# State-space layers: the order of VectorE's scans and products, and where ScalarE's copies and SiLUs stand

### What does this kernel compute?

```python
def _selective_scan(u, delta, A, Bm, Cm, D):
    def step(h, inp):
        u_t, d_t, b_t, c_t = inp
        dA = jnp.exp(d_t[:, :, None] * A)
        h = dA * h + (d_t * u_t)[:, :, None] * b_t[:, None, :]
        y = jnp.einsum('bds,bs->bd', h, c_t)
        return (h, y)
    ...
    return ys.transpose(1, 0, 2) + u * D

def _mamba_layer(x, in_w, cw, cb, xp_w, dtw, dtb, A_log, D, ow):
    xi, z = jnp.split(jnp.einsum('bld,ed->ble', x, in_w), 2, axis=-1)
    xc = silu(causal_conv(xi, cw) + cb)                       # 4 taps, by channel
    dt, Bm, Cm = jnp.split(jnp.einsum('bld,ed->ble', xc, xp_w), [DT_RANK, DT_RANK + D_STATE], axis=-1)
    delta = softplus(jnp.einsum('blr,dr->bld', dt, dtw) + dtb)
    y = _selective_scan(xc, delta, -jnp.exp(A_log), Bm, Cm, D)
    return jnp.einsum('bld,od->blo', y * silu(z), ow)
```

### What does the change do?

VectorE takes four units as scan, scan, scan, product, product, scan, product, where it took each scan with its product. The first unit's product stays with GpSimd. Side work of VectorE (gate, delta, du, taps, mix, add) keeps its group or moves within a unit or so. On TensorE the four `xi` of the next pass come ahead of the four `z`, all of them at one place, and `dt` comes in two pairs. On ScalarE the copies get other places, the two SiLUs stand directly behind each other after unit 11 (they stood after units 10 and 15), Exp and Ln of the softplus stand after units 19 and 21 (16 and 17 before), two units apart.

```diff
@@ -961,9 +961,11 @@
         for K in range(PASSES):
             if 0 < K < PASSES - 1:
                 order += [("out", K - 1, i) for i in range(2)]
+            if K + 1 < PASSES:
+                order += [("xi", K + 1, i) for i in range(4)]
             order += [("z", K, i) for i in range(4)]
             if K + 1 < PASSES:
-                order += [("xi", K + 1, i) for i in range(4)] + [("xp", K + 1, i) for i in range(2)] + [("dt", K + 1, i) for i in range(4)]
+                order += [("xp", K + 1, i) for i in range(2)] + [("dt", K + 1, i) for i in range(4)]
         step = {what: n for n, what in enumerate(order)}
         bank = lambda *what: aside[:, step[what] % 2, :]
 
@@ -1159,20 +1161,21 @@
                         if 0 < K < PASSES - 1:
                             output(K - 1, 0)
                             output(K - 1, 1)
-                    if p == 2:
+                    if p == 2 and following:
+                        for i in range(4):
+                            xi(K + 1, i)
+                    if p == 5:
                         for i in range(4):
                             z(K, i)
-                    if p == 5 and K == PASSES - 1:
+                    if p == 9 and K == PASSES - 1:
                         output_rows(0)
                         output_rows(1)
-                    if following and 4 <= p < 8:
-                        xi(K + 1, p - 4)
                     if following and p == 10:
                         xp(K + 1, 0)
                         xp(K + 1, 1)
-                    if following and p == 11:
-                        for i in range(4):
-                            dt(K + 1, i)
+                    if following and p in (11, 13):
+                        dt(K + 1, p - 11)
+                        dt(K + 1, p - 10)
                     if p == 17:
                         pass_over(K, 1)
             add_states(PASSES * UNITS // QUADS - 1)
@@ -1282,27 +1285,33 @@
                     if p == 3 and 0 < K < PASSES - 1:
                         copy_out(K - 1, 0)
                         copy_out(K - 1, 1)
-                    if 4 <= p < 6:
-                        copy_z(K, 2 * (p - 4))
-                        copy_z(K, 2 * (p - 4) + 1)
-                    if p == 15:
+                    if following and p in (4, 5):
+                        copy_xi(K + 1, p - 4)
+                    if p == 7:
+                        if following:
+                            copy_xi(K + 1, 2)
+                            copy_xi(K + 1, 3)
+                        copy_z(K, 0)
+                        copy_z(K, 1)
+                    if p in (8, 9):
+                        copy_z(K, p - 6)
+                    if p == 11:
+                        if following:
+                            silu_xc(K + 1)
                         silu_z(K)
                     if following:
-                        if 6 <= p < 10:
-                            copy_xi(K + 1, p - 6)
-                        if p == 10:
-                            silu_xc(K + 1)
-                        if p == 12:
-                            copy_xp(K + 1, 0)
-                            copy_xp(K + 1, 1)
-                        if 13 <= p < 15:
-                            copy_dt(K + 1, 2 * (p - 13))
-                            copy_dt(K + 1, 2 * (p - 13) + 1)
-                        if p == 16:
+                        if p in (12, 13):
+                            copy_xp(K + 1, p - 12)
+                        if p == 15:
+                            copy_dt(K + 1, 0)
+                            copy_dt(K + 1, 1)
+                        if p in (16, 17):
+                            copy_dt(K + 1, p - 14)
+                        if p == 19:
                             soft_exp(K + 1)
-                        if p == 17:
+                        if p == 21:
                             soft_ln(K + 1)
-                        if p == 24 and K % BATCH == 0 and K + 2 < PASSES:
+                        if p == 27 and K % BATCH == 0 and K + 2 < PASSES:
                             columns_of(K // BATCH + 1)
 
         @block.gpsimd
@@ -1382,42 +1391,58 @@
                 delta_of(0, h)
             for h in range(NH):
                 du_of(0, h)
+            def scan(U):
+
+                dve.wait_ge(s["exp_done"], U + 1)
+                dve.wait_ge(s["drive_done"], U + 1)
+                if on_pool(U):
+                    if by_pool(U):
+                        dve.wait_ge(s["prod_g"], by_pool(U))
+                    held = state_g
+                else:
+                    held = decay[:, U % 2, :]
+                dve.tensor_tensor_scan(held, decay[:, U % 2, :], drive[U % 3], 0.0, ALU.mult, ALU.add).then_inc(s["scan_done"], 1)
+
+            def weigh(U):
+
+                K, h, sg, _, _, _ = unit(U)
+                if h == 0:
+                    dve.wait_ge(c_loaded[sg], 16 * (K + 1))
+                if U >= RING_P:
+                    dve.wait_ge(s["y_done"], (U - RING_P) // QUADS + 1)
+                dve.wait_ge(s["scan_done"], U + 1)
+                dve.tensor_tensor(prod[:, U % RING_P, :], decay[:, U % 2, :], c_rep[:, sg, :], ALU.mult).then_inc(s["prod_v"], 1)
+
             for K in range(PASSES):
                 following = K + 1 < PASSES
-                for p in range(UNITS):
-                    U = K * UNITS + p
-                    _, h, sg, j, _, _ = unit(U)
-                    dve.wait_ge(s["exp_done"], U + 1)
-                    dve.wait_ge(s["drive_done"], U + 1)
-                    if on_pool(U):
-                        if by_pool(U):
-                            dve.wait_ge(s["prod_g"], by_pool(U))
-                        held = state_g
-                    else:
-                        held = decay[:, U % 2, :]
-                    dve.tensor_tensor_scan(held, decay[:, U % 2, :], drive[U % 3], 0.0, ALU.mult, ALU.add).then_inc(s["scan_done"], 1)
-                    if p == 1 and K:
+                for q in range(UNITS // QUADS):
+                    U = K * UNITS + q * QUADS
+                    scan(U)
+                    scan(U + 1)
+                    if q == 0 and K:
                         gate_y(K - 1, 1)
-                    if p == 17:
+                    if q == 4:
                         gate_y(K, 0)
+                    scan(U + 2)
+                    weigh(U + 1)
+                    weigh(U + 2)
                     if following:
-                        if 19 <= p < 21:
-                            delta_of(K + 1, p - 19)
-                        if 21 <= p < 23:
-                            du_of(K + 1, p - 21)
-                        if p == 26 and K % BATCH == 0 and K + 2 < PASSES:
-                            taps_of(K // BATCH + 1)
-                    elif p in (9, 11):
-                        mix((p - 9) // 2)
-                    elif p in (10, 12):
-                        add_x((p - 10) // 2)
-                    if not on_pool(U):
-                        if h == 0:
-                            dve.wait_ge(c_loaded[sg], 16 * (K + 1))
-                        if U >= RING_P:
-                            dve.wait_ge(s["y_done"], (U - RING_P) // QUADS + 1)
-                        dve.wait_ge(s["scan_done"], U + 1)
-                        dve.tensor_tensor(prod[:, U % RING_P, :], decay[:, U % 2, :], c_rep[:, sg, :], ALU.mult).then_inc(s["prod_v"], 1)
+                        if q == 5:
+                            delta_of(K + 1, 0)
+                            delta_of(K + 1, 1)
+                        if q == 6:
+                            du_of(K + 1, 0)
+                            du_of(K + 1, 1)
+                            if K % BATCH == 0 and K + 2 < PASSES:
+                                taps_of(K // BATCH + 1)
+                    elif q == 2:
+                        mix(0)
+                        mix(1)
+                    elif q == 3:
+                        add_x(0)
+                        add_x(1)
+                    scan(U + 3)
+                    weigh(U + 3)
             gate_y(PASSES - 1, 1)
             for n in range(2, 4):
                 mix(n)
```

### What did one profiled run look like?

The page is one execution under the profiler, slowest core; times in us unless marked ns, Lnnn a source line. Parts: engine busy times, 40 slices in busy tenths (PEclk is TensorE's granted clock), DMA queues, the critical chain, the costliest instruction groups (busy, mean ns, idle before and its releaser), DMA issues.

```text
span 1936.0 us, 20641 instructions
## 1 busy us (share of the span) xinstructions
PE 1313.4 (68%) x6008; PEld 579.6 (30%) x6008; DVE 1387.2 (72%) x1847; ACT 892.3 (46%) x900; POOL 830.2 (43%) x364
## 2 busy tenths in 40 slices
PE   4658899898989689999836283652837447273433
PEld 2223333333334557676411020210202112020101
DVE  7476667666772423233248999989899898989997
ACT  3204555555557232323347355473644637355342
POOL 5200000000000100000048788978888788888885
PEclk9789999999999889999867585775867768586656
DMA  5540110220000000000062423426124251323420
GB/s 175 130 82 9 33 28 4 32 32 1 0 1 1 22 8 16 22 16 19 3 248 79 165 113 116 162 92 225 69 87 172 101 206 68 129 114 129 174 77 11
DMA packets 56558, 153.42 MB, mean 79 GB/s; under 512 B 8805, under 2 KB 16534, under 8 KB 56198
## 3 DMA queue, kind: packets, MB, share of 16 engines
q1 hardware_dynamic: 56506, 152.80, 24.2%
HBM read 127.80 MB, written 24.77 MB: 79 GB/s over the span
## 4 chain that ended last, share of the span: by engine, by line
DVE 20%; PE 11%; issue 9%; ACT 9%; DMA 2%; POOL 1%; SPq 0%; DVEq 0%; ACTq 0%; POOLq 0%
DVE m_decay L1398 13%; PE m_aside L1069 5%; DVE early L1398 3%; DVE m_prod L1420 3%; ACT m_decay L1265 2%; DMA m_du_rep<-du_scr 1%; PE m_aside L1096 1%; ACT L1265 1%; PE m_aside L1104 1%; POOL xn L1319 1%; PE m_y L1127 1%; ACT m_soft L1240 1%; PE m_y L1137 1%; PE m_aside L1077 1%; ACT m_xc L1199 1%
## 5 line engine op out<-in xcount | busy, mean ns | idle before, releaser
L1319 POOL TENSOR_TENSOR xn<-m_du_rep,m_b_rep 128x1024 f32<-128x1024 f32 x171 | 420.8, 2474 | 376.4 <-DMA m_du_rep<-du_scr 330.0
L1137 PE MATMUL m_y<-m_prod,m_ysel 128*32 128x512 f32 x1024 | 205.5, 946 | 371.0 <-DVE m_prod L1420 371.0
L1265 ACT ACTIVATE m_decay<-m_delta_rep,m_neg_a 128x1024 f32<-128x1024 f32 x256 | 284.9, 1116 | 352.2 <-DVE m_prod L1420 312.2
L511 ACT ACTIVATE c_probs<-c_pst 128x1024 f32<-128x1024 f32 x256 | 259.7, 1024 | 210.2 <-PE c_pst L425 108.6
L1398 DVE TENSOR_TENSOR_SCAN m_decay<-m_decay,xn 128x1024 f32<-128x1024 f32 x128 | 292.7, 2287 | 20.0 <-ACT m_decay L1265 17.8
L1420 DVE TENSOR_TENSOR m_prod<-m_decay,m_c_rep 128x1024 f32<-128x1024 f32 x192 | 234.6, 1222 | 28.0 <-PE m_y L1137 10.9
L529 DVE CUSTOM_DVE_ANT_0 c_junk<-c_pmax,c_window 128x512 bf16<-128x512 f32 x256 | 176.5, 691 | 105.2 <-PE c_pmax L403 78.6
L390 POOL COPY c_v_cur<-v_all 128x256 f32 x8 | 3.2, 402 | 531.9 <-PE c_po L453 531.6
L403 PE MATMUL c_pmax<-c_kpack,c_qpack 114*128 (+1 forms) x512 | 201.4, 395 | 43.5 <-DVE c_mx L529 28.9
L1319 POOL TENSOR_TENSOR early<-m_du_rep,m_b_rep 128x1024 f32<-128x1024 f32 x85 | 210.2, 2472 | 30.4 <-DVE m_decay L1398 22.4
L425 PE MATMUL c_pst<-c_qpack,c_kpack 117*128 (+1 forms) x512 | 193.0, 388 | 28.8 <-DMA c_qpack<-c_neg_rows 19.5
(11 more groups left out here) (158 smaller groups left out, 1545.1 us busy)
## 6 DMA issues: line engine op xcount, KB each, us to landing
m_delta_rep<-delta_scr SPq DMA_DIRECT2D x64, 512.0 KB, 7.1
m_du_rep<-du_scr SPq DMA_DIRECT2D x64, 512.0 KB, 7.7
m_b_rep<-bc_scr SPq DMA_DIRECT2D x32, 512.0 KB, 4.0
m_c_rep<-bc_scr SPq DMA_DIRECT2D x32, 512.0 KB, 5.0
delta_scr<-m_delta SPq DMA_DIRECT2D x16, 512.0 KB, 2.6
du_scr<-m_soft SPq DMA_DIRECT2D x16, 512.0 KB, 3.0
c_qpack<-parts_scr SPq DMA_DIRECT2D x72, 64.0 KB
c_kpack<-parts_scr SPq DMA_DIRECT2D x72, 64.0 KB
```

The costliest lines, as they stand in the source:

```text
L511: act.activation(probs[:, j % 8, :], pst[:, j % 2, :], ACT.Exp).then_inc(s["exp_done"], 1)
L1137: mm = pe.matmul(y[D_PER * j:D_PER * (j + 1), cut(n)], ysel[:, :], prod[:, (QUADS * Q + j) % RING_P, cut(n)], start=False, stop=True, skip ...
L1265: act.activation(decay[:, U % 2, :], delta_rep[:, r, :], ACT.Exp, scale=neg_a[:, K // BATCH % 2, p:p + 1]).then_inc(s["exp_done"], 1)
L1319: pool.tensor_tensor(drive[U % 3], du_rep[:, r, :], b_rep[:, sg, :], ALU.mult).then_inc(s["drive_done"], 1)
```

### How fast was the old version?

| | |
|---|---|
| median of 3 executions | 1949.58 us (1947.06 to 1952.8) |
| the profiled execution: time, span | 1937.75 us, 1936.0 us |
| VectorE busy over the span | 1387.2 us (72%) |
| TensorE, ScalarE, GpSimd busy | 1313.4, 892.3, 830.2 us |
| 1215 to 1440 us: VectorE, ScalarE, GpSimd, TensorE busy | 209.2, 121.0, 187.9, 122.0 us of 225 |
| 256 scans, mean of one | 2.29 us |
| 192 products on VectorE, mean of one | 1.22 us |
| 256 decays, mean of one | 1.12 us |
| granted clock of TensorE, mean | 0.817 |

### What was expected?

VectorE was taken to set the pace in the state-space stage. New waits of 57 us replace 42 us, so 15 us are added and 8 us saved by the order: 1956 us, between 1936 and 1973 us.

### Faster or slower?

The kernel after takes 2003.94 us (2000.7 to 2009.03, 6 executions) against 1951.19 us (1945.24 to 1968.13, 6 executions) before, medians that lie 53 us apart.

The account below looks back on a forecast made before the run.

Parts of the forecast that it names:

- the largest term held against the change: ScalarE's merged SiLUs and later logarithm make VectorE wait 6.3 us in each of 7 passes, 44 us.
- the order of scans and products saves 8 us net: VectorE, state-space stage: 11 us saved over 64 groups, taken as 8 us since gates or deltas already fill some gaps.
- 0.17 us net for each group of four: VectorE's new order saves 0.34 us per group; the fourth scan, held by a later decay, loses 0.17 us.
- the merged SiLUs cost 4.0 us and the logarithm 2.3 us of waiting a pass: VectorE waits on ScalarE: SiLU chain 8.6 us against 4.65 us of work, logarithm 6.7 against 4.4 us.
- the convolutions at one place may cost 1.5 us in 6 passes: Four convolutions together ahead of TensorE's addition of states may cost another 1.5 us in 6 passes.
- the waits replaced were 42 us: Old waits that the new ones replace: about 28 us for decays and some 14 us for others.
- 57 us of waits: New waits in all: 44 us for SiLUs and logarithm, the convolutions' 1.5 us in 6 passes, copies about 4 us.

### Why was the prediction right in direction and far too small?

The forecast was 1956 us against 1949.58 us, slower with a chance of 0.47, and a range up to 1973 us. Measured were 2003.94 us, ratio 1.0254 (1.0225 to 1.0284). The direction is in part luck: the largest term held against the change, 44 us for SiLUs and logarithm, is there as waiting, but moving these functions did not lengthen the kernel, and two causes that the forecast had small or not at all did.

**The main cause: VectorE, which paces the state-space stage, waits 107.7 us for decays of ScalarE and additions of TensorE, where it waited 50.6 us.** The stage from the first scan to the end grew by 57.7 us in the profiled executions: waits +57.1, busy +6.8, gaps -6.1 us. Two parts of the change bring the loss. Along one path, each step measured: VectorE's new order alone took the ratio to 1.0193; the new places of SiLUs, Exp, Ln and dt on top of it brought it down to 1.0098 (1973.23 us); the four convolutions at one place ahead of TensorE's addition of the first group took it up to 1.0254. The convolutions are the largest piece in the kernel after, but not by a clear margin: with VectorE's old loop put back instead, and all else as after, the kernel took 1977.53 us, ratio 1.0115.

- **That the order of scans and products saves 8 us net: right in an undisturbed group, wrong over the stage.** Forecast were 0.17 us net for each group of four. An undisturbed group fell from 12.8 to 12.5 us, and the gaps of the stage from 19.9 to 13.8 us. But with the new order alone, and VectorE's side products kept out of GpSimd's way, VectorE waited 21 us longer (71.9 us against 50.6 us), and the saving was gone.
- **That the merged SiLUs cost 4.0 us and the logarithm 2.3 us of waiting a pass: right as waits.** The trace has 3.80 and 2.46 us. The way to work this out held: add ScalarE's chain between two decays (decay, load, SiLU, SiLU, load, decay, 8.6 us) and compare it with what VectorE can do meanwhile (4.65 us). With these functions replaced by plain copies the waits fell by 37 us in sum, but the ratio only from 1.0254 to 1.018.
- **That the convolutions at one place may cost 1.5 us in 6 passes, 9 us: this is the step that failed.** The prediction gave no working for it. VectorE waits 7.0 us at them in each of 6 passes, 42 us. Some of this comes back when they stand elsewhere: with them put back behind z the waits fell by 21.8 us (107.7 to 85.9 us) and the ratio from 1.0254 to 1.0098, about 30 us. The four take 14.0 us of TensorE in the kernel before as well (from 1365.85 us), but there they stand behind the addition of the first group (1364.00 us). Ahead of it they hold up two things at once: the copies, behind which ScalarE's decays stand (2.21 + 1.14 us), and the addition, which frees the ring slot for the product of unit 6 (3.67 us).
- **That the waits replaced were 42 us: a little low.** They were 50.6 us; of the kernel after the forecast was 57 us of waits and it had 107.7 us. Besides the 33 us missed at the convolutions, some 18 us lie in many small waits; 6.3 us of these stand at the very end and are the same in the kernel before.
- **What the prediction put at nothing: VectorE's own side products.** Delta and du read two tensors in SBUF and write SBUF. Moved in pairs behind products, two dus took 5.02 us, since they came upon GpSimd at work; the 14 dus rose from 24.9 to 35.3 us. With the new order alone, where the deltas are hit too, the kernel took 1991.51 us (ratio 1.0193); with each delta and du right behind a scan that also releases GpSimd, 1939.55 us beside 1943.59 us of the kernel before (ratio 0.9999). There 21 us more of waits take up 7 us less of gaps and 14 us less of busy time, of which 7 us are dus that no longer meet GpSimd, a saving that is not the order's. So the order itself gains nothing, and may cost about 0.4%.
- **The terms were added as if they stood alone, and they don't.** With SiLUs, Exp, Ln and dt back at their old places the waits fell by 10.8 us, but the time did not (2010.18 us): behind the wait for the logarithm the deltas had met an almost idle GpSimd and cost 18.4 us, and without it they cost 35.3 us. On top of the new order alone the new places of these functions even took about 1% off (1.0193 to 1.0098): the waits stayed about the same (82.6 and 85.9 us), and the deltas fell from 35.4 to 18.0 us.

The Trainium skill, in "SBUF — State Buffer", section "Who interferes with whom", says that a VectorE instruction with two SBUF inputs contends with a GpSimd instruction that reads SBUF, that the port pair the two engines share is "an exclusive lock", and that "Issue order, not op shape, decides who blocks." The traces mostly agree: two deltas behind a running GpSimd product took 5.03 us, and where the delta came 0.18 us first it took 1.21 us and GpSimd's product 3.27 us in place of 2.4 us. The products of states with C, of which one input lies in PSUM, kept at 1.21 to 1.22 us in both kernels, which fits that rule too. One case fits the order of issue less well: with VectorE's old loop and the new places a delta that started at 1321.89 us stood 3.75 us, while GpSimd's product that started after it, at 1322.20 us, ran its full speed of 2.36 us.

How the 57 us split between the convolutions, the tables and the order is known only as differences that depend on what else is changed: the convolutions cost about 1.6% with the tables moved (1.0098 to 1.0254), and about 0.7% without (1.0193 to 1.0263, with intervals that overlap). Neither the convolutions alone nor the tables alone were moved in the kernel before, and no run has the whole change with deltas and dus apart, so what that would give back is not shown.

### What carries over to other kernels?

When side work of another engine is moved, add up its whole chain between two of its deliveries to the pacing engine, and then ask what stands behind it in the queue: a burst put ahead of the operation that frees a buffer delays both. Place a product of VectorE with two SBUF inputs right behind the instruction for whose end GpSimd is waiting too, so that GpSimd, which had slack here, does the waiting; behind a scan while GpSimd was still at work a delta took 3.75 us. And when a wait is removed, look at what it had kept out of the way of others.

### What did the runs show that I had not expected?

- One and the same product of 128x1024 f32 on VectorE took 1.20 us or 2.57 us on average, by whether GpSimd's product was already running: with the order alone the 28 of them took 70.9 us, where the kernel before has 41.7 us.
- A wait can pay for itself in part: the kernel after without table loads waits 37 us less (107.7 to 71.0), but is busy 16 us more (875.7 to 891.6), and its ratio falls only from 1.0254 to 1.018.
- A change of table shows in ScalarE's timeline as a load of 1.28 us, with the SiLU starting 0.02 us behind its end (1293.41 + 1.28 to 1294.71 us). The Trainium skill, in "ScalarE: Activation LUTs", section "What ACT_TABLE_LOAD costs", has the same load, about 1283 ns, and about 1380 ns of drain beside it; this trace shows no such gap between load and SiLU, and the sums here go by the trace.
